# Redrawn engine orders and wider idle products in a fused transformer block

**Trace summary.** The page is one execution under the profiler, slowest core; times in us unless marked ns, Lnnn a source line. Parts: engine busy times, 40 slices in busy tenths (PEclk is TensorE's granted clock), DMA queues, the critical chain, the costliest instruction groups (busy, mean ns, idle before and its releaser), DMA issues.

```text
span 114.5 us, 2872 instructions; the slowest of 8 cores (112.3 to 114.5 us)
## 1 busy us (share of the span) xinstructions
PE 99.9 (87%) x928; PEld 82.6 (72%) x928; DVE 81.8 (71%) x340; ACT 74.9 (65%) x258; POOL 35.5 (31%) x70
## 2 busy tenths in 40 slices
PE   6999999949999989788895998879699879699990
PEld 6999788638896669465594997558499758477750
DVE  0361798656667999998989999997516296619931
ACT  4007669994992999976235998820247849956950
POOL 5040304960201018429998332211420001400010
PEclk9999999999999999999999999999999999999999
DMA  1999999999999945002000000000000000000101
GB/s 52 209 233 334 307 281 236 257 267 321 321 311 383 319 165 64 27 3 91 10 0 0 9 0 3 0 0 0 6 0 0 0 0 0 0 6 0 45 3 46
DMA packets 5086, 12.33 MB, mean 108 GB/s; under 512 B 776, under 2 KB 1360, under 8 KB 4944
## 3 DMA queue, kind: packets, MB, share of 16 engines
q1 hardware_dynamic: 4928, 11.89, 35.8%
q10 hardware_dynamic: 144, 0.26, 0.6%
HBM read 11.89 MB, written 0.27 MB: 106 GB/s over the span
## 4 chain that ended last, share of the span: by engine, by line
PE 54%; DVE 17%; ACT 13%; issue 8%; POOL 6%; DVEq 0%; POOLq 0%; ACTq 0%
PE bank L1245 8%; ACT probs L822 7%; PE bank L1150 7%; PE bank L1366 6%; PE bank L1321 5%; PE bank L1237 4%; PE bank L1341 4%; PE bank L1260 4%; PE bank L1357 4%; DVE left L1058 3%; PE bank L1375 3%; DVE left L1048 3%; DVE top L1053 3%; PE bank L1214 2%; DVE probs L1064 2%
## 5 line engine op out<-in xcount | busy, mean ns | idle before, releaser
L822 ACT ACTIVATE probs<-bank,minus_max 128x128 f32<-128x128 f32 x76 | 24.6, 385 | 5.7 <-DVE minus_max L1009 3.5
L1366 PE MATMUL bank<-h_t_S,w_m 128*128 128x128 f32 x128 | 15.3, 276 | 1.7 <-ACT h_t_S L763 1.7
L1366 PEld LDWEIGHTS bank<-h_t_S,w_m 128*128 128x128 f32 x128 | 14.7, 192 | 2.0 <-issue 2.0
L1321 PE MATMUL bank<-ident,probs 128*128 128x128 f32 x96 | 14.3, 278 | 2.1 <-DVE probs L1064 1.3
L844 ACT COPY probs_t<-bank 128x512 f32<-128x512 f32 x24 | 13.7, 623 | 3.7 <-PE bank L1321 3.5
L1321 PEld LDWEIGHTS bank<-ident,probs 128*128 128x128 f32 x96 | 10.6, 141 | 4.8 <-issue 2.7
L763 ACT ACTIVATE h_t_S<-bank,mod_all 128x128 f32<-128x128 f32 x16 | 6.4, 458 | 10.6 <-PE bank L1214 5.6
L725 POOL COPY inv_t<-inv 128x128 f32<-128x128 f32 x12 | 3.9, 328 | 27.0 <-DVE inv L1091 27.0
L669 POOL TENSOR_TENSOR ln_rstd<-ln_mv,minus_half 128x1 f32<-128x1 f32 x10 | 5.6, 559 | 20.4 <-DVE ln_mv L964 20.3
L1150 PE MATMUL bank<-ident 128*128 128x128 f32 x76 | 10.0, 278 | 0.8 <-ACT probs L822 0.7
L1009 DVE TENSOR_REDUCE minus_max<-bank 128x4 f32<-128x512 f32 x16 | 10.2, 682 | 0.4 <-PE bank L1260 0.3
(11 more groups left out here) (131 smaller groups left out, 208.3 us busy)
## 6 DMA issues: line engine op xcount, KB each, us to landing
w_m<-in_w_m1a SPq DMA_DIRECT2D x1, 1024.0 KB, 20.2
w_m<-in_w_m1b SPq DMA_DIRECT2D x1, 1024.0 KB, 22.3
w_m<-in_w_m SPq DMA_DIRECT2D x1, 1024.0 KB, 21.8
bias_rows<-in_bias_rows SPq DMA_DIRECT2D x1, 640.0 KB, 13.2
w_qkv<-in_w_qk_S SPq DMA_DIRECT2D x1, 512.0 KB, 6.4
w_kv_X<-in_w_kv_X SPq DMA_DIRECT2D x1, 512.0 KB, 9.5
w_mods_X<-in_w_mods_X SPq DMA_DIRECT2D x1, 512.0 KB, 10.4
w_mods_C<-in_w_mods_C SPq DMA_DIRECT2D x1, 512.0 KB, 15.7
```

The source lines that it names most:

```text
L822: e = nc.scalar.activation(probs[:, n, i], src[i], ACT.Exp, bias=minus_max[:, n, i:i + 1], accum_out=None if k == "X" else sums[:, n, at:a ...
L1321: e = nc.tensor.transpose(d[:, P * j:P * j + P], probs[:, n, SLOTS * g + j], ident[:])
L1366: e = nc.tensor.matmul(d[:, P * j:P * j + P], w_m1[:, c, at:at + P], h_t["M"][:, n, c], start=(c == 0), stop=(c == CK - 1))
```

**Starting point.**

| what | value |
|---|---|
| time, median of 3 (lowest, highest) | 116.38 us (116.08, 116.95) |
| span of the profiled execution, slowest core | 114.5 us |
| granted TensorE clock, mean of each core | 0.997 to 1.000 |
| busy: TensorE, VectorE, ScalarE, GpSimd | 99.9, 81.8, 74.9, 35.5 us |
| records of idle products on the identity (two per product) | 76, 10.0 us |
| second modulation product group of S | from 7.99, 0.89 us |
| four transposes of S's weights; one half of X's keys; gate of X | 0.44, 0.45, 0.56 us |
| bytes read from HBM | 11.89 MB, nearly all before 43 us |

**Reference program.**

```python
# per sequence: x (128, 256), ctx (128, 256), cond (256); 16 heads of 16
m = silu(cond) @ w_ada + b_ada           # nine vectors: shift, scale, gate for S, X and M
x = x + self_attn(ln(x) * (1 + sc) + sh) * gate             # S
x = x + topk_cross_attn(ln(x) * (1 + sc) + sh, ctx) * gate  # X: softmax over the 16 largest scores of 128
x = x + swiglu(ln(x) * (1 + sc) + sh) * gate                # M: hidden 1024
x = x + attn(ada_ln(x, cond), ada_ln(ctx, cond))            # L: ctx normed and modulated as "C"
```

**Change tried.** Every part gets another planned time, so that each engine's order and the banks differ; the split of work between the engines stays nearly the same. The parts `idle` go from 38 products of 128 columns in seven places to 4 of 512 columns in four. The function that makes them also serves the warm-up, whose ten products move 512 columns each too. The loads and their order stay.

```diff
@@ -69,262 +69,260 @@
 DUE = {
-    "first_mods 0": (4322,),
-    "first_mods 1": (6996,),
-    "turn S": (6774, 7884,),
-    "k S 0": (9445, 12736,),
...
-    "pturn S 3": (20625, 24470,),
...
-    "pturn S 1": (18371, 29567,),
...
-    "v L": (39636, 38772,),
-    "k L 0": (40499, 38328,),
...
-    "k L 1": (40943, 37884,),
...
-    "k X 0": (25842, 22940,),
...
-    "score X 0": (30011, 47942,),
-    "score X 1": (30638, 48569,),
...
-    "gate X": (24914,),
...
-    "add L": (100225, 104923,),
...
-    "idle 6": (4444,),
-    "idle 5": (7962, 96587,),
-    "idle 2": (43214, 46173, 56253, 99088,),
-    "idle 14": (51902,),
+    "first_mods 0": (5265,),
+    "stats S": (5485, 6065,),
+    "idle 1": (6181, 39564, 52541, 94871,),
...
+    "first_mods 1": (7635,),
...
+    "turn S": (8531, 8749,),
...
+    "k S 0": (9824, 11616,),
...
+    "pturn S 1": (19574, 34534,),
...
+    "pturn S 3": (20659, 30145,),
...
+    "k X 0": (26262, 32369,),
...
+    "score X 0": (28466, 46439,),
...
+    "score X 1": (29006, 46979,),
...
+    "gate X": (36711,),
...
+    "k L 1": (70893, 52073,),
...
+    "v L": (54006, 89746,),
...
+    "k L 0": (55272, 67096,),
...
+    "add L": (98400, 102838,),
...
 }
@@ -1147,7 +1145,8 @@
             def idle_products(d, t, count):
 
                 for _ in range(count):
-                    nc.tensor.matmul(d[:, 0:P], t, t, start=True, stop=True)
+                    nc.tensor.matmul(d.rearrange("p (j t) -> p j t", t=P), t,
+                                     t.unsqueeze(1).broadcast_to([P, 512 // P, P]), start=True, stop=True)
 
             pe.wait_ge(warm_ready, 1)
             idle_products(bank[BANKS - 1], warm, WARM)
```

More of the change, by code:

```diff
@@ L71 @@
 DUE = {
-    "first_mods 0": (4322,),
-    "first_mods 1": (6996,),
-    "turn S": (6774, 7884,),
-    "k S 0": (9445, 12736,),
[L76 to L84, removed]
-    "pturn S 3": (20625, 24470,),
-    "k X 1": (28235, 34647,),
-    "pturn S 0": (18815, 25287,),
@@ L88 @@
-    "pturn S 1": (18371, 29567,),
[L89 to L97, removed]
-    "k X 0": (25842, 22940,),
-    "turn X": (27149, 43954,),
-    "q X 0": (28679, 45398,),
-    "q X 1": (29123, 45842,),
-    "score X 0": (30011, 47942,),
-    "score X 1": (30638, 48569,),
@@ L104 @@
-    "mods M": (31377,),
-    "mods C": (33105,),
-    "gate X": (24914,),
[L107 to L110, removed]
-    "v L": (39636, 38772,),
-    "k L 0": (40499, 38328,),
-    "mods_turn L": (44176,),
-    "k L 1": (40943, 37884,),
[L115 to L222, removed]
-    "add L": (100225, 104923,),
[L224 to L290, removed]
-    "negate 0": (33129, 53543,),
-    "wgate X": (47716, 53688,),
@@ L293 @@
-    "gbias X": (50542, 48936,),
-    "mask_pick 2": (46082, None,),
-    "pre X": (52042, 49864,),
-    "gbias M": (52720, 51219,),
-    "mask_pick 0": (41182, None,),
-    "tsub 1": (47309, 65191,),
-    "tsub 0": (39634, 59734,),
-    "mask_pick 1": (38414, 62027,),
-    "spread X 0": (42402, 65597,),
-    "spread X 1": (49614, 67931,),
-    "mask_pick 3": (None, 56796,),
-    "rstd M": (54908, 72743,),
-    "pre M": (56118, 73860,),
-    "rstd L": (75781, 91365,),
-    "pre L": (76897, 92482,),
@@ L308 @@
-    "spread L 0": (93160, 102282,),
-    "spread L 1": (89795, 102532,),
-    "sub S 0": (15773, None,),
-    "psum S 0": (18403, None,),
-    "sub S 1": (None, 21879,),
-    "psum S 1": (None, 29484,),
-    "pick 2": (None, 66519,),
-    "pick 0": (None, 62419,),
-    "pick 3": (48662, None,),
-    "sub L 0": (88227, None,),
-    "psum L 0": (91377, None,),
-    "sub L 1": (None, 99025,),
-    "psum L 1": (None, 100804,),
-    "sub L 3": (None, 99625,),
-    "psum L 3": (None, 101405,),
-    "kcols": (5430,),
@@ L324 @@
-    "idle 6": (4444,),
-    "idle 5": (7962, 96587,),
-    "idle 2": (43214, 46173, 56253, 99088,),
-    "idle 14": (51902,),
+    "first_mods 0": (5265,),
+    "stats S": (5485, 6065,),
+    "idle 1": (6181, 39564, 52541, 94871,),
+    "cols": (6645,),
+    "rstd S": (7336, 6827,),
+    "norm S": (8006, 7416,),
+    "first_mods 1": (7635,),
+    "kcols": (7746,),
+    "turn S": (8531, 8749,),
+    "first_mods_out": (8732,),
+    "mod S": (8980, 9644,),
+    "k S 0": (9824, 11616,),
+    "q S 0": (10272, 13810,),
@@ new lines @@
+    "k_out_act S 0": (10474,),
+    "q S 1": (10720, 17714,),
+    "q_out S 0": (11140, 16461,),
+    "k S 1": (11168, 13362,),
+    "stats C": (12673, 11285,),
+    "q_out S 1": (11385, 18364,),
+    "k_out S 1": (11865, 18224,),
+    "score S 0": (12064, 19034,),
+    "k_out S 0": (None, 12269,),
+    "cturn": (22207, 12604,),
+    "score S 1": (12822, 20119,),
+    "rstd C": (13435, 19106,),
+    "max S 2": (13571, 22667,),
+    "max S 0": (14171, 21468,),
+    "gate S": (14258,),
+    "exp S 2": (14287, 25104,),
@@ new lines @@
+    "sub S 0": (14886,),
+    "max S 3": (15486, 20868,),
+    "exp S 0": (15675, 23571,),
+    "v S": (15986, 16850,),
+    "max S 1": (16086, 24529,),
+    "ccopy": (23323, 16213,),
+    "psum S 0": (16686,),
+    "exp S 1": (16802, 27365,),
+    "gate_out S": (17291,),
+    "v_out S": (17890, 18743,),
+    "pturn S 2": (18162, 30731,),
+    "pturn S 0": (18598, 26710,),
+    "exp S 3": (18609, 21935,),
+    "inv S 0": (18628, 29486,),
+    "spread S 0": (18858, 29716,),
+    "pcopy_dve S 2": (19077,),
@@ new lines @@
+    "pturn S 1": (19574, 34534,),
+    "gbias S": (19615, 29964,),
+    "pcopy_act S 0": (19997, 30496,),
+    "iturn S 0": (20010, 30581,),
+    "inv S 1": (20164, 27987,),
+    "norm C": (28436, 20279,),
+    "spread S 1": (20394, 28217,),
+    "icopy S 0": (20489, 35667,),
+    "pcopy_act S 1": (20632, 35175,),
+    "wgate S": (20642, 30650,),
+    "pturn S 3": (20659, 30145,),
+    "iturn S 1": (21095, 35902,),
+    "value S 0": (21204, 36135,),
+    "pcopy_act S 3": (21300, 32536,),
+    "value S 1": (21674, 33353,),
@@ new lines @@
+    "icopy S 1": (21792, 36476,),
+    "pre S": (21877, 31885,),
+    "onorm S 0": (22068, 37065,),
+    "out S": (22425, 37410,),
+    "onorm S 1": (22457, 36855,),
+    "mods X": (23289,),
+    "add S": (23489, 38528,),
+    "v X": (23759, 24623,),
+    "stats X": (23949, 40922,),
+    "rstd X": (24711, 41684,),
+    "mods_copy X": (24959,),
+    "norm X": (25300, 42471,),
+    "mods_turn X": (25487,),
+    "k X 1": (25596, 32861,),
+    "mods_out X": (25800,),
+    "turn X": (26044, 42936,),
@@ new lines @@
+    "k_out X 1": (26245,),
+    "k X 0": (26262, 32369,),
+    "mod X": (26492, 43359,),
+    "sub S 1": (None, 26649,),
+    "k_out X 0": (27249,),
+    "q X 0": (27336, 44203,),
+    "v_out X": (28102, 27653,),
+    "q X 1": (27784, 44651,),
+    "q_out X 0": (27986, 44853,),
+    "q_out X 1": (28434, 46114,),
+    "score X 0": (28466, 46439,),
+    "psum S 1": (None, 28766,),
+    "score X 1": (29006, 46979,),
+    "mods M": (29675,),
+    "top 1": (29755, 50042,),
+    "mods_copy M": (30351,),
@@ new lines @@
+    "top 0": (30539, 52165,),
+    "mods C": (31223,),
+    "top 2": (31323, 60727,),
+    "mods_copy C": (31899,),
+    "pcopy_act S 2": (None, 32044,),
+    "cut 0": (32107, 55979,),
+    "negate 0": (32571, 54220,),
+    "negate 1": (32724, 52705,),
+    "negate 2": (32877, 63192,),
+    "cut 1": (33167, 54919,),
+    "exp X 0": (33283, 58634,),
+    "rest 0": (34227, 57823,),
+    "rest 1": (35011, 57039,),
+    "last 0": (35795, 59667,),
+    "k_out_act X 0": (None, 35810,),
+    "tsub 0": (35910, 58747,),
@@ new lines @@
+    "gate X": (36711,),
+    "mask 0": (36971,),
+    "last 1": (37275, 58607,),
+    "exp X 1": (37592, 56807,),
+    "mask_pick 0": (37777,),
+    "turn C": (38718, 38274,),
+    "gate_out X": (38335,),
+    "mods_turn C": (38492,),
+    "k_out_act X 1": (None, 38608,),
+    "cut 2": (38873, 62151,),
+    "pturn X 0": (39108, 62286,),
+    "texp 0": (39274, 62364,),
+    "mask 1": (39496, 59783,),
+    "tsum 0": (39933, 63211,),
+    "exp X 2": (40117, 63911,),
+    "top 3": (40138, 48083,),
@@ new lines @@
+    "mask_pick 1": (40302, 60589,),
+    "pcopy_act X 0": (41133, 62927,),
+    "mods_out C": (41502,),
+    "inv X 0": (41572, 64200,),
+    "pturn X 1": (41633, 62722,),
+    "rest 2": (41687, 63416,),
+    "negate 3": (42193, 51866,),
+    "pcopy_act X 1": (42274, 63419,),
+    "spread X 0": (42346, 64699,),
+    "last 2": (42801, 64315,),
+    "gate M": (43154,),
+    "iturn X 0": (43614, 65386,),
+    "cut 3": (43861, 48982,),
+    "icopy X 0": (44023, 66136,),
+    "mask 2": (44166,),
+    "gate_out M": (44921,),
@@ new lines @@
+    "mask_pick 2": (44972,),
+    "exp X 3": (45098, 52146,),
+    "value X 0": (45099, 65495,),
+    "rest 3": (45114, 51036,),
+    "mods_turn M": (45569,),
+    "onorm X 0": (45898, 66947,),
+    "last 3": (46108, 53529,),
+    "tsub 1": (46203, 64340,),
+    "texp 1": (46643, 64927,),
+    "mod C": (53162, 46865,),
+    "mods_out M": (47168,),
+    "tsum 1": (47238, 65375,),
+    "pick 3": (47443,),
+    "pturn X 2": (47519, 66355,),
+    "pturn X 3": (48218, 64950,),
+    "wgate X": (48245, 59106,),
```

(98 more changed lines are left out.)

**After the run.** Slower: a run takes 3.0% more time than it did.

The changed kernel took 120.17 us (median; 119.71 to 120.37), beside it the kernel before 116.66 us: a ratio of 1.0295, 95% interval 1.0239 to 1.0351. Ratios leave out slow executions, those more than 1.5% above the fastest of their kernel among them. The traced execution spans 117.9 us on its slowest core, 3.4 us more than before.

The account below looks back on a forecast made before the run. The prediction took TensorE to bound the kernel where the change acts first, and VectorE behind the scores of cross attention. It summed 116.4+5.5-1.9-0.3 = 119.7 and forecast 119.6 us, range 117.0 to 122.0.

Parts of the forecast that it names:

- Its size: Ten warm-up products ahead of everything, now 512 columns each: they end near 11.8 us and the keys begin 5.5 us late.
- the rate rises at 5.46 us: In the warm-up: TensorE's rate rises as late as before, with two and a half of the ten products done by then.
- The eleven short idle products: Ahead of the keys: the new order drops them, 2.5 us, already counted in the keys' start near 15.8 us.
- The work moved behind the first scores of cross attention: One gate product group, one key projection and two transpose groups go behind these scores, giving 1.9 us back.
- The forecast of the scores, 3.6 us late: First scores of cross attention, at 33.80 us before: 3.6 us late, from keys 5.5 late and 1.9 given back.
- no room to catch up behind these scores: Behind the scores of cross attention: VectorE, busy 21.60 of 22 us, cannot make up the 3.6 us delay.
- A gain of 0.3 us from the later orders: Later stages, with L's keys and values moved into holes: some 0.3 us may be given back.
- The fallen clock: Further on: fewer idle products save nothing certain, and a fallen clock would cost; no size given.
- The rival: Longer warm-up products raise the rate earlier, costing only 4 us; lighter start and orders give 5: near 115.2 (faster by over 1%: 0.08).
- The main term: Start of the kernel: the wider warm-up makes the keys begin 5.5 us late, the largest term of the sum.

**Why the prediction was right, and where its steps missed.**

**The main cause is the warm-up.** The ten products that TensorE does ahead of everything now move 512 columns each, as the function that makes them also serves the warm-up. With that alone put into the kernel before, it took 122.92 us, a ratio of 1.0533 (6.2 us more). With that alone taken out of the changed kernel, the ratio fell from 1.0295 to 0.9759, which is 6.3 us (about 1 us either way, as it rests on two executions). With six of these products instead of ten the changed kernel took 116.25 us instead of 119.8 to 120.2. So between six and ten products each microsecond of it reaches the end (3.5 us of warm-up, 3.5 us of time): TensorE is busy nearly without a gap from the keys to the scores of cross attention (20.27 of 20.91 us on one core), and what follows waits for these scores.

**Its size** was read from two rates: products at half rate in the warm-up, full rate behind it, and 0.43 us for a product over 256 columns at full rate. That gave an end of the warm-up at 11.8 us (11.9 by the same rates without rounding on the way); it came at 11.73 on the slowest core and at 11.36 to 12.81 over the eight. The keys were forecast at 15.8 us and began at 15.64 on the slowest core. One assumption was only roughly true, that the rate rises at 5.46 us: over the cores of three executions with the wide warm-up and the new orders the ten products take 10.28 to 11.93 us. The Trainium skill, "TensorE: Matmul & The Clock Gate", Part 1, says that the warm-up budget is one of time and not a number of products, and that the point of the change varies as it does not start with the kernel. By that rule a wider product costs its full-rate time beyond that point, and the trace agrees: 10.69 us, where ten products at half rate would have been 17.4 (ten times 1.74, the estimate for one).

**The eleven short idle products that the new order drops ahead of the keys** were put at 2.5 us, already counted in the way to the keys. That way, from the end of the warm-up to the keys, shrank by 0.85 us only, from 4.76 to 3.91. Behind the second modulation products TensorE now stands idle for 0.84 us of it, waiting for ScalarE to write the modulated input, where five of the idle products had run (1.12 us). The forecast kept 1.34 us for that gap, and it took 1.26: right in size, with idle products before and a wait after.

**The work moved behind the first scores of cross attention** was put at 1.9 us, by the durations of a gate, a key projection and two groups of transposes. The step was mis-sized. On core 3, at a granted clock of 1.00 before and after, the stretch from keys to scores went from 21.76 to 20.91 us, 0.85 less. Its rows, before and after (stretch, length, busy time of TensorE, its weight loads, VectorE, ScalarE, GpSimd, granted clock, DMA share, GB/s):

```profile
10.85:32.61 21.76, 21.76 (x207) 18.05 (x206) 15.95 (x38) 19.12 (x77) 7.70 (x12) 1.00 1.00 299
16.72:37.63 20.91, 20.27 (x186) 16.19 (x186) 15.00 (x36) 16.11 (x69) 5.16 (x9) 1.00 1.00 293
```

TensorE's work in it fell by 1.49 us, and 0.64 us of holes came, in which it waits mostly for ScalarE. On the slowest cores the difference looks like 2.4 us (23.58 to 21.19), since core 0 of the kernel before had stood still for 1.58 us for no cause that its trace shows, while on core 6 after the change a granted clock of 0.81 to 0.88 from 25 to 29 us added 0.3. The forecast of the scores, 3.6 us late, thus landed near the 3.03 of the slowest cores by chance: over the eight cores they are 4.6 us late in the mean, on core 3 5.0 (32.61 to 37.63).

**VectorE was said to have no room to catch up behind these scores**, as it was busy 21.60 of 22 us there. That was wrong as said. On cores that keep the clock, the two score groups of cross attention (first and second sequence) are 18.1 us apart after the change and 19.0 before, 0.9 given back between them. On core 3 VectorE was busy 17.81 of the 18.99 us before and 17.31 of the 18.08 after: half a microsecond less work, and 0.4 less idle time. Which move of the new orders does it was not tried.

**A gain of 0.3 us from the later orders**, with the last stage's keys and values moved into holes, did not come as a sum: 0.9 is gained there at the full clock, and on cores where the clock fell to 0.50 for some 3 us the distance is 19.1 to 19.6 us, so they lose 1.0 to 1.5. From the first scores to the last output product it went from 77.01 us on core 0 before to 76.22 on core 0 and 77.33 on core 6 after.

**The fallen clock was named only in passing**, and it is real: fewer idle products leave a hole, and behind it the clock halves on about half of the cores. Two more wide products in the hole kept the clock at 1.00 up to the second scores on every core, but took only 0.2 us off the time, which the intervals do not tell from nothing. With the changed kernel compared core by core, those with a short warm-up are ahead and fall, those with a long one are behind and keep the clock; the slowest core is one of either, and sparing the first leaves the second. Why only those that are ahead fall stays open: in one execution two cores had TensorE busy 2.14 and 2.15 of the 4 us from 48 to 52, and only the second fell. The other, smaller loss (0.81 on all cores of die 1, 0.3 us) was not foreseen. Its cause stays open too; the repeat of the changed kernel did not show it.

**The rival** (longer products raise the rate earlier, so that the start costs only 4 us, and lighter orders give 5, which is 115.4 by its own terms and was put at 115.2) failed in its first half: the warm-up cost 6.2. In its second the orders do give back something, 2.8 us (1.9 to 3.8), measured with the narrow warm-up. So the net is 6.2-2.8 = 3.4 us, against 3.5 measured at first and 2.8 in the repeat (119.76 against 116.94). The forecast had it as 5.5-1.9-0.3 = 3.3, where the 5.5 (15.8-10.22 is 5.6) already holds a gain of the orders ahead of the keys (the warm-up is 6.3 us longer, the keys 5.4 later). The main term and its path were right; that the smaller ones, 1.9 and 0.3 and nothing for the clock, sum to so near the result is partly luck.

**What stays open.** The traced spans show 1.7 us of the orders' gain (119.6 us with the old orders and the wide warm-up, 117.9 with the new ones), the times of the same two executions 2.5 (122.17 and 119.71). The time exceeds the longest span by 2.6 us in the first and 1.8 in the second. So it is in general: 1.7 to 1.9 us in all 26 executions with the new orders, 1.9 to 3.0 with the old ones. What lies in the other 0.8 is outside of what the trace records, and no run here tells.

**What to carry to other kernels.**

Before a filler is made longer, look for everyone who calls it: one that stands ahead of the first real product can cost its whole length, whatever the later orders gain, and three runs with it wide, narrow and shortened show that. A start that is too short has its own limit: with the narrow warm-up the first products of several cores waited for their loads, and six wide products gave the time of the kernel before with no such wait in the trace. Read the duration of a stretch on several cores, as a stall on the core that ended last can pass for work that the change will save. In this kernel, idle products that kept the clock in one hole paid little, as the clock fell at the next hole on two cores and the cores that they helped were not alone in ending last.

**What the runs showed of the hardware.**

- TensorE's rate rises from half to full at a moment that differs by core and execution: the same ten wide products took 10.28 to 11.93 us. In the stretch 0 to 5.5 us the granted clock reads 1.00 even so; only the durations show the half rate (in the kernel before 0.22 us per record, 0.11 behind).
- The clock fell to 0.50 for 3 to 4 us after TensorE had been busy for about half of the time (on core 6 1.04 of the 2 us from 48 to 50, 1.10 of those from 50 to 52), and this cost the core 1.3 us. Another core, in the repeat of the changed kernel, was busy 1.50 and 0.64 us in these stretches and kept 1.00, so this is no rule.
- The granted clock read 0.81 from 26 to 28 us on all four cores of one die at once, with TensorE busy 1.79 of the 2 us on core 6; between keys and scores these cores lost 0.3 us against those of the other die.
- An early start can be worth less than it looks: with the narrow warm-up and the new orders one core's first modulation product waited for its load until 9.5 us.
